# First attention: token-wise projection with turned keys and queries, and dummy matmuls between its units

## The chip, the cores and the metric

The program runs on the eight cores of one Trainium2 chip, each working on 2 of the 16 batch rows. The cores exchange nothing. The metric is the device time in microseconds (us) of the slowest core. A core has five engines with instruction streams of their own: PE (TensorE, matmuls), DVE (VectorE), ACT (ScalarE), POOL (GpSimd) and SP (SyncE, which here only starts transfers). Each executes its stream in order and waits on semaphores that the others raise. Matmuls write PSUM banks, and the other engines read them.

## The reference, cut to what matters

Two layers, each of attention, a second mixing block and a feed-forward block, with a layer norm behind each of the six. The change touches only the first attention (D = 256, 16 heads in 4 key groups, T = 128 tokens, head half DH = 16):

```python
q = (x @ Wq).reshape(B, T, H, 2 * DH).transpose(0, 2, 1, 3)
k = (x @ Wk).reshape(B, T, KV, 2 * DH).transpose(0, 2, 1, 3)
v = (x @ Wv).reshape(B, T, KV, 2 * DH).transpose(0, 2, 1, 3)
q1, q2 = (q[..., :DH], q[..., DH:])        # k1, k2 alike
# _rope: o1 = x1*c - x2*s ; o2 = x1*s + x2*c over neighbouring pairs, on q1, q2, k1, k2
a1 = softmax(q1 @ k1.T * scale + causal mask)     # a2 alike
lam = exp(sum(lambda_q1*lambda_k1)) - exp(sum(lambda_q2*lambda_k2)) + LAMBDA_INIT
out = einsum((a1 - lam * a2), v)           # then group norm, affine, @ Wo
x = layernorm(x + out)
x = layernorm(x + xattn(ctx, ctx, x, ssm_kernel, D, 8))   # the long convolution
```

## The kernel before, in words

The whole kernel is one straight program per engine: five functions at the end of `program` list, by hand, what each engine does in which order. `banks` are the eight PSUM banks of 512 fp32 columns.

**Projections** (`projections0`). The two rows of the batch are cut into `NW` = 5 items each: keys, and four query groups. For an item, PE multiplies 256 weight columns (128 projected columns and 128 "partner" columns, in which the two members of each rotated pair are swapped) by the transposed tokens: 4 matmuls of 128 columns (L325), result with heads on the partitions and tokens along the row. DVE multiplies it by the cosine and sine tables (`rotate`, L261) and adds the halves (`add`, L268). `mask_keys` (L273) makes the zero-padded key tile `kz` of the two head halves. Items 0 to 2 come before the first unit; the others stand in units 0 to 5 by the table `items`; the values (`project_values`, L334) stand in unit 6. The number `lam` and the tile `sign` are computed on DVE (L286 to L296), in front of and behind the first maximum.

**Units** (`heads0`). There are 8 units (2 batch rows x 4 query groups), numbered k = 0 to 7. Unit k passes through: PE scores (L460, two matmuls that lay the causal mask, then L468, four small matmuls), DVE row maximum over 1024 scores (L407), ACT eight exponentials of 128 x 128 (L400), DVE reciprocal (L427) and factor (L437, `recip` times `sign`, both in SBUF), POOL scaling of 1024 columns (L390), DVE difference of the two halves (L447, `a_diff`, both inputs in SBUF), PE turn of the difference (L480, four transposes), DVE or ACT copy of the turned tile (L411). The score tiles are two, so the scores of unit k + 2 wait for the exponentials of unit k: the first mask matmul for four of them, the second for all eight. In the loops of DVE and PE the steps of three units lie behind each other: round k does the maximum of k, reciprocal and factor of k - 1, difference of k - 2, turn of k - 3. 

**Around it.** POOL builds the products of the context (`pool_pairs`, L683, four of 1024 columns) and adds `D` to the kernel rows (`pool_rows`, L668). SP waits for the latter, writes the rows to DRAM (`c_rows_dram`), reads them back as the 2 MB Toeplitz tile `c_toep`, and starts the weights of the first expert block behind it. After unit 7 come the convolution's matmuls (L697, L698), which need `c_toep` and the pairs, the values (L487), the group-norm statistics (L552), the output projection, and then the rest of the two layers.

`keep_clock(n)` (L1903) issues n matmuls of 128 x 128 ones that nobody reads.

Of the kernel before, what the change touches and what calls it, by code (L numbers as in the profile page):

```python
# [191 lines left out]
def projections0(nc, m, env, inp):  # L192

    bank = env["bank"]
    Q, kz, V, sign = (env[n] for n in ("Q", "kz", "V", "sign"))
    w, K, rot = env["p0_w"], env["p0_K"], env["p0_rot"]
    NW = REP0 + 1
    ITEMS = B * NW  # L200
# [15 lines left out]
    lam = m.sem("p0_lam")  # L216
    projected = m.sem("p0_projected")
    v_projected = m.sem("p0_v_projected")
    v_done = m.sem("p0_v_done")
    roped = m.sem("p0_roped")  # L220
    added = m.sem("p0_added")
    kz_done = m.sem("p0_kz_done")

    def columns(n):

        return slice(2 * n * P, min(2 * n + 2, 2 * NW + 1) * P)

    def load(sp, n):
        w_src = inp["a0_w"].rearrange("k p n -> p k n")
        sp.dma_start(w[:, :, columns(n)], w_src[:, :, columns(n)]).then_inc(w_in[n], 16)  # L230
# [12 lines left out]

    def sync_rest(sp):
        sp.dma_start(lam_in[:, :, :].rearrange("p a d -> p (a d)"), inp["lambdas"].partition_broadcast(P))\
            .then_inc(lam_in_done, 16)
        for n in range(3, NW + 1):
            load(sp, n)

    def act(act):  # L250
        act.wait_ge(lam, 2)
        nc.scalar.activation(lam_exp[:, :], lam_sum[:, :], ACT.Exp).then_inc(lam, 1)

    def rotate(dve, i):
# [9 lines left out]
    def add(dve, i):
        b, n = divmod(i, NW)
        dve.wait_ge(roped, i + 1)
        out = K[:, b, :] if n == 0 else Q[:, b, n - 1, :]
        nc.vector.tensor_tensor(out, rot[:, i % 2, 0, :], rot[:, i % 2, 1, :], ALU.add).then_inc(added, 1)  # L268

    def mask_keys(dve, b):  # L270

        dve.wait_ge(added, b * NW + 1)
        nc.vector.tensor_tensor(kz[:, b, :, :], K[:, b, :].unsqueeze(1).broadcast_to([P, 2, T]),  # L273
                                row_mask[:, :].unsqueeze(2).broadcast_to([P, 2, T]), ALU.mult).then_inc(kz_done, 1)

    def dve_first(dve):
        rotate(dve, 0)
        add(dve, 0)
        mask_keys(dve, 0)
        for i in range(1, EARLY):  # L280
            rotate(dve, i)
            add(dve, i)
# [2002 lines left out]
```

## Time and profile before

| | us |
|---|---|
| Time, median of 3 runs | 225.61 (224.35 to 225.74) |
| The profiled execution's own time | 223.66 |
| Its span on the slowest core (core 3) | 221.9 |
| Spans of the 8 cores | 216.2 to 221.9 |
| Busy on core 3: PE, DVE, POOL, ACT | 194.4, 172.0, 122.6, 108.7 |

The profile shows one execution. Times in it count from the first instruction of a core. "Idle before" names what ended an engine's wait. The granted clock is 1.00 at TensorE's full 2.4 GHz and 0.50 at 1.2 GHz. It is averaged over a stretch, so a value between the two means that the clock changed within it. Before the first record of the clock (10.2 us on core 3) the views print 1.00 whatever the clock was.

### The profile page before, as it was taken

The page shows a single profiled execution, that of the slowest core. Times are in us where ns is not written, and L with a number is a line of the kernel's source. Part 1 is how long each engine was busy: PE and PEld are TensorE (multiplying, and loading weights), DVE is VectorE, ACT ScalarE, POOL GpSimd, SP SyncE. Part 2 cuts the span into 40 slices and gives each one's busy share as a digit, 9 for nine tenths or more (in the row PEclk, how much of TensorE's full clock was granted, in tenths as well). Part 3 has the DMA queues.
Part 4 walks back from the last instruction along what each step waited for, and adds up shares of the span by engine and source line. Part 5 has one row for each costly group of instructions (what it writes and reads, how often), then busy time and mean ns, then how long its engine had stood idle before and what let it go on. Part 6 is the DMA issues. An engine that isn't in the chain of part 4 may idle for free.

```text
span 221.9 us, 4089 instructions; the slowest of 8 cores (216.2 to 221.9 us)
## 1 busy us (share of the span) xinstructions
PE 194.4 (88%) x1322; PEld 169.9 (77%) x1322; DVE 172.0 (78%) x401; ACT 108.7 (49%) x363; POOL 122.6 (55%) x130
## 2 busy tenths in 40 slices
PE   7895999989956999999998989999999998659881
PEld 6752666667846999998787979999999997637760
DVE  0498589884489549766967899999998978699874
ACT  2026669877622074308341776876876845131020
POOL 3285366766585618906943368667686752156221
PEclk9998599999996799999999999999999999988996
DMA  5771898000699820566740434977977000000001
GB/s 118 218 197 34 210 280 309 7 3 0 190 272 285 275 98 1 120 184 223 204 153 0 104 135 142 291 221 260 328 210 260 4 0 4 0 0 0 0 3 47
DMA packets 19845, 29.90 MB, mean 135 GB/s; under 512 B 3024, under 2 KB 9456, under 8 KB 19824
## 3 DMA queue, kind: packets, MB, share of 16 engines
q1 hardware_dynamic: 19824, 29.64, 44.7%
q8 instruction: 11, 0.18, 0.3%
q14 instruction: 10, 0.08, 0.1%
HBM read 29.34 MB, written 0.29 MB: 134 GB/s over the span
## 4 chain that ended last, share of the span: by engine, by line
PE 38%; DVE 25%; DMA 15%; POOL 9%; issue 8%; SPq 3%; ACT 2%; DVEq 0%; POOLq 0%
DMA a_wv_raw<-in_a_wv 9%; PE scores L92 8%; PE scores L468 4%; DMA p_lam_in<-in_lambdas 3%; PE bank L325 3%; PE bank L757 3%; POOL m_w_lo L857 3%; DVE a_w_full L1149 3%; DMA m_w_raw<-in_m_w 3%; PE scores L81 3%; PE bank L1014 2%; DVE X L144 2%; PE bank L1409 2%; POOL ln_rstd L172 2%; PE scores L460 1%
## 5 line engine op out<-in xcount | busy, mean ns | idle before, releaser
L400 ACT ACTIVATE a_probs<-scores,a_negmax 128x128 f32<-128x128 f32 x64 | 22.5, 384 | 8.4 <-DVE a_negmax L407 8.4
L857 POOL TENSOR_TENSOR m_w_lo<-m_w_raw,m_w_hi 128x1024 fp32r<-128x1024 f32 x8 | 19.0, 2380 | 10.9 <-ACT m_w_hi L849 10.5
L390 POOL TENSOR_TENSOR a_scaled<-a_probs,a_factor 128x1024 f32<-128x1024 f32 x8 | 17.5, 2183 | 12.2 <-DVE a_factor L437 12.2
L1174 POOL TENSOR_TENSOR a_w_lo<-a_w_full,a_w_hi 128x512 fp32r<-128x512 f32 x16 | 21.3, 1334 | 3.7 <-ACT a_w_hi L1164 3.6
L172 POOL TENSOR_TENSOR ln_rstd<-ln_var_eps,minus_half 128x1 f32<-128x1 f32 x12 | 6.9, 585 | 27.7 <-DVE ln_var_eps L132 27.6
L1246 POOL TENSOR_TENSOR a_normed<-a_probs,a_recip 128x256 f32<-128x256 f32 x16 | 11.4, 711 | 18.5 <-DVE a_recip L1307 18.4
L1149 DVE TENSOR_TENSOR a_w_full<-a_w_raw 128x512 f32<-128x512 f32 x16 | 18.9, 1179 | 0.4 <-DMA a_w_raw<-in_a_w 0.4
L1267 ACT ACTIVATE a_probs<-scores,a_negmax 128x128 f32<-128x128 f32 x32 | 11.5, 364 | 15.3 <-DVE a_negmax L1296 15.3
L1903 PE MATMUL scores<-ones 128*128 128x128 f32 x112 | 16.0, 292 | 1.1 <-DVE ones L2054 1.1
L325 PEld LDWEIGHTS bank<-p_xT,p_w 128*128 128x128 f32 x80 | 13.5, 257 | 4.2 <-DMA p_w<-in_a_w 2.2
L325 PE MATMUL bank<-p_xT,p_w 128*128 128x128 f32 x80 | 15.2, 357 | 1.2 <-DMA p_w<-in_a_w 0.9
L1903 PEld LDWEIGHTS scores<-ones 128*128 128x128 f32 x112 | 15.0, 206 | 1.2 <-DVE ones L2054 1.1
L92 PE MATMUL scores<-XTh,m_w_hi 128*128 128x256 f32 x64 | 13.9, 299 | 0.9 <-DVE m_hid L972 0.7
L1182 POOL TENSOR_TENSOR a_wv_lo<-a_wv_full,a_wv_hi 128x256 fp32r<-128x256 f32 x16 | 14.4, 900 | 0.0
L184 ACT ACTIVATE XTh<-bank 128x256 fp32r<-128x256 f32 x6 | 2.3, 384 | 24.6 <-PE bank L178 24.3
L400 ACT ACTIVATION_READ_ACCUMULATOR a_probs<-scores,a_negmax 128x1 f32 x64 | 14.3, 224 | 0.0
L92 PE MATMUL scores<-XTh,a_w_hi 128*128 128x256 f32 x64 | 14.1, 301 | 0.0
L972 DVE TENSOR_TENSOR m_hid<-m_act_g,scores 128x256 f32<-128x256 f32 x16 | 6.2, 414 | 9.1 <-ACT m_act_g L898 9.0
L92 PE MATMUL scores<-XTh,a_w_lo 128*128 128x256 f32 x64 | 12.9, 283 | 0.0
L1206 DVE TENSOR_TENSOR a_o_lo<-a_o_full,a_o_hi 128x256 fp32r<-128x256 f32 x16 | 12.9, 807 | 0.0
L468 PE MATMUL scores<-p_kz,p_Q 32*128 32x256 f32 x64 | 12.5, 460 | 0.4
L92 PE MATMUL scores<-XTl,a_w_hi 128*128 128x256 f32 x64 | 12.9, 282 | 0.0
(245 smaller groups left out, 623.2 us busy)
## 6 DMA issues: line engine op xcount, KB each, us to landing
a_w_raw<-in_a_w SPq DMA_DIRECT2D x16, 512.0 KB, 5.4
m_w_raw<-in_m_w SPq DMA_DIRECT2D x8, 512.0 KB, 6.8
a_wv_raw<-in_a_wv SPq DMA_DIRECT2D x8, 512.0 KB, 6.4
a_o_raw<-in_a_wo SPq DMA_DIRECT2D x16, 256.0 KB, 4.4
c_toep<-c_rows_dram SPq DMA_DIRECT2D x1, 2048.0 KB, 13.3
m_w_down<-in_m_down SPq DMA_DIRECT2D x8, 256.0 KB, 5.9
p_w<-in_a_w SPq DMA_DIRECT2D x5, 256.0 KB, 5.6
n_wo<-in_a_wo SPq DMA_DIRECT2D x1, 512.0 KB, 4.3
```

Of the source, the lines that this page charges most:

```text
L92: last = nc.tensor.matmul(out, weights[i](n), x[k](n), start=(i == k == n == 0), stop=(k == 1 and n == tiles - 1))
L325: last = nc.tensor.matmul(proj_ps[i % 2][:, half * T:(half + 1) * T], w[:, dt, c], xT[:, dt, tokens(b)], start=(dt == 0), stop=(dt == DT - 1))
L390: nc.gpsimd.tensor_tensor(scaled[:, u % 2, :, :], probs[:, u % 3, :, :], factor[:, u % 2, :].unsqueeze(2).broadcast_to([P, R, T]), ALU.mult)\
L400: nc.scalar.activation(probs[:, k % 3, r, :], s_all[k % 2][:, r * T:(r + 1) * T], ACT.Exp, bias=negmax[:, k % 2, r:r + 1], accum_out=sums[ ...
L468: nc.tensor.matmul(banks[h][:, i * 2 * T:(i + 1) * 2 * T], Q[c, b, j, :], kz[c, b, :, :].rearrange("p r s -> p (r s)"), start=False, stop= ...
L857: nc.gpsimd.tensor_tensor(w_lo[:, e % RING, :, :], w_raw[:, e % RAW, :, :], w_hi[:, e % RING, :, :].bitcast(F32), ALU.subtract).then_inc(w ...
L1149: nc.vector.tensor_tensor(w_full[:, h % 2, :, :], w_raw[:, h % RAW, :, 0, :], w_raw[:, h % RAW, :, 1, :], ALU.mult)\
L1174: nc.gpsimd.tensor_tensor(w_lo[:, h % RING, :, :], w_full[:, h % 2, :, :], w_hi[:, h % RING, :, :].bitcast(F32), ALU.subtract).then_inc(wl ...
L1182: nc.gpsimd.tensor_tensor(wv_lo[:, c % 2, dt, :], wv_full[:, dt, :], wv_hi[:, c % 2, dt, :].bitcast(F32), ALU.subtract).then_inc(wvlo_done, 1)
L1206: nc.vector.tensor_tensor(o_lo[:, h % RING, :], o_full[:, h % 2, :], o_hi[:, h % RING, :].bitcast(F32), ALU.subtract).then_inc(olo_done, 1)
L1267: nc.scalar.activation(probs[:, k % 2, b, :], scores_of(k)[:, b * T:(b + 1) * T], ACT.Exp, bias=negmax[:, k % 2, b:b + 1], accum_out=sums[ ...
L1903: nc.tensor.matmul(banks[2][:, 0:P], env["ones"][:, :], env["ones"][:, :], start=True, stop=True)
```

## The change

PE now multiplies the transposed tokens (stationary) by the weights (moving): the result has tokens on the partitions and 768 projected columns along the row, in one group of 512 (`project`, 2 matmuls) and one of 256 (`project_rest`, 2 matmuls, the last query group and the values) for each batch row. There are no partner columns. DVE rotates in three parts of 256, 256 and 128 columns (`rope`): times the sine table into `p_swapped`, times the cosine table in place in PSUM, then additions of each half with the swapped half of the other, which also place the keys of the two head halves into zeroed tiles (6 additions in part 0, 2 in parts 1 and 2). PE turns the six 128-column tiles with the identity (`turn`, 3 transposes each), and ACT copies them to `p_kq` (`act_copy`, 384 columns) and the values to `V` (`act_values`, 128 columns). The scale of the scores is now in the key half of the table.

The six steps of batch row 1 stand in units 0 to 3. From unit 4 on PE issues 3 dummy matmuls between the scores and the turn. At the start there are 9 instead of 6, and 5 more stand before the first turn. The `lam` chain is later, and its last three instructions are on POOL (`pool_sign`). POOL's four pair products are reordered, the last one behind its fifth scaling. The tables and the identity are loaded from ACT's queue.

```diff
-        sp.dma_start(trig[:, :, :], inp["trig"]).then_inc(const_in, 16)
-        sp.dma_start(row_mask[:, :], inp["row_mask"]).then_inc(const_in, 16)
+        sp.dma_start(w[:, 0, 0:WIDE], inp["a0_w"][0]).then_inc(w_in[0], 16)
+        sp.dma_start(xT[:, 0, :, :], inp["xT"][0]).then_inc(x_in[0], 16)
+        sp.dma_start(w[:, 1, 0:WIDE], inp["a0_w"][1]).then_inc(w_in[1], 16)
+        sp.dma_start(w[:, :, WIDE:WIDE + REST], inp["a0_w_rest"]).then_inc(rest_in, 16)
+        sp.dma_start(xT[:, 1, :, :], inp["xT"][1]).then_inc(x_in[1], 16)
...
+    def rope(dve, b, i):
...
+        nc.vector.tensor_tensor(groups(swapped[:, 0:width], i), groups(source(i), i), table(1, i), ALU.mult)\
+            .then_inc(times_sin, 1)
+        dve.wait_ge(times_sin, n + 1)
+        nc.vector.tensor_tensor(groups(source(i), i), groups(source(i), i), table(0, i), ALU.mult)\
+            .then_inc(times_cos, 1)
+        dve.wait_ge(times_cos, n + 1)
...
+        if i == 0:
+            for a in range(2):
+                for h in range(2):
...
+                    last = nc.vector.tensor_tensor(*heads, ALU.add)
...
+        for a in range(2):
+            last = nc.vector.tensor_tensor(halves_of(out, a), halves_of(source(i)[:, start:width], a),
+                                           halves_of(swapped[:, start:width], 1 - a), ALU.add)
...
+    def project(pe, b):
         pe.wait_ge(x_in[b], 16)
+        if b:
+            pe.wait_ge(roped, ROPES * (b - 1) + ROPED[1])
+        for dt in range(DT):
+            pe.wait_ge(w_in[dt], 16)
+            last = nc.tensor.matmul(wide_ps[:, 0:WIDE], xT[:, b, dt, :], w[:, dt, 0:WIDE],
+                                    start=(dt == 0), stop=(dt == DT - 1))
...
+    def turn(pe, b, part):
+        pe.wait_ge(roped, ROPES * b + (ROPED[b] if part == 0 else ROPED[2]))
+        if b == part == 1:
+            pe.wait_ge(copied, 3)
...
+    def act_copy(act, b, part):
+        act.wait_ge(turned, 2 * b + part + 1)
...
-        pe.wait_ge(p0["kz_done"], b + 1)
-        pe.wait_ge(p0["added"], b * p0["rows"] + j + 2)
+        pe.wait_ge(p0["copied"], 2 * b + (1 if j == 0 else 2))
...
             if u == 0:
-                pe.wait_ge(env["ident_in"], 16)
+                pe.wait_ge(p0["copied"], 2 * B)
...
+        if h % NP == 0:
+            pe.wait_ge(paired, LB * (h // NP + 1))
...
         def _(act):
-            pr["act"](act)
+            pr["act_load"](act)
+            pr["act_copy"](act, 0, 0)
+            pr["act_copy"](act, 0, 1)
+            pr["act_values"](act, 0)
             for k in range(h0["units"]):
                 h0["act"](act, k)
+                if k == 0:
+                    pr["act_lambda"](act)
+                if k in (1, 2):
+                    pr["act_copy"](act, 1, k - 1)
+                if k == 2:
+                    pr["act_values"](act, 1)
...
             for k in range(h0["units"] + 2):
                 h0["dve_max"](dve, k)
                 if k == 0:
+                    pr["dve_lambda"](dve)
+                if k < 3:
+                    pr["rope"](dve, 1, k)
                 h0["dve"](dve, k)
...
+            keep_clock(9)
+            pr["project"](pe, 0)
+            pr["project_rest"](pe, 0)
+            keep_clock(5)
+            pr["turn"](pe, 0, 0)
             for k in range(h0["units"]):
                 h0["pe_scores"](pe, k)
+                if k == 0:
+                    pr["turn"](pe, 0, 1)
+                    pr["project"](pe, 1)
+                    pr["project_rest"](pe, 1)
+                if k in (2, 3):
+                    pr["turn"](pe, 1, k - 2)
+                if k >= 4:
+                    h0["pe_free"](pe)
+                    keep_clock(3, 7)
                 h0["pe"](pe, k)
```

PE's stream from the scores of unit 5 to the turn of its round, before (L325 is a projection item, L480 the turn of a difference):

```order
L460 MATMUL scores<-causal,ident_b 128x512 [waits a0_exped,p0_added,p0_kz_done]
L460 MATMUL scores<-causal,ident_b 128x512 [waits a0_exped]
L468 MATMUL scores<-p_kz,p_Q 128x256 x2
L468 MATMUL scores<-p_kz,p_Q 128x256 [waits a0_scored] x2
L325 MATMUL bank<-p_xT,p_w 128x128 [waits p0_roped,p0_x_in1,p0_w_in4]
L325 MATMUL bank<-p_xT,p_w 128x128 x3
L480 MATMUL bank<-ident,a_diff 128x128 [waits a0_diff_done,a0_dT_done]
L480 MATMUL bank<-ident,a_diff 128x128 x3
```

The same engine now, from the scores of unit 3 (L490, L498) to the scores of unit 4 and the dummies (L1937) behind them:

```order
L490 MATMUL scores<-causal,ident_b 128x512 [waits a0_exped,p0_copied]
L490 MATMUL scores<-causal,ident_b 128x512 [waits a0_exped]
L498 MATMUL scores<-p_kq 128x256 x2
L498 MATMUL scores<-p_kq 128x256 [waits a0_scored] x2
L361 MATMUL bank<-ident,p_rows 128x128 [waits p0_copied,p0_roped]
L361 MATMUL bank<-ident,p_rows 128x128 x2
L510 MATMUL bank<-ident,a_diff 128x128 [waits a0_diff_done,p0_copied]
L510 MATMUL bank<-ident,a_diff 128x128 x3
L490 MATMUL scores<-causal,ident_b 128x512 [waits a0_exped,p0_copied]
L490 MATMUL scores<-causal,ident_b 128x512 [waits a0_exped]
```

The four projection matmuls of each unit are gone; in round 3 the last turn of the keys and queries and the first turn of a difference now wait for ACT's copies (`p0_copied`), which stand behind the exponentials of units 1 and 2.

POOL's stream from the pair products to the scalings, before:

```order
L683 TENSOR_TENSOR c_pairs<-c_C 128x8x128 [waits c0_c_in] x2
L668 TENSOR_TENSOR c_kernel_rows<-c_kernel_rows,c_d_rows 16x1 [waits c0_rows_in]
L683 TENSOR_TENSOR c_pairs<-c_C 128x8x128 [waits c0_c_in] x2
L542 TENSOR_SCALAR n_gain<-n_gn_w 128x4 [waits n0_w_in]
L543 TENSOR_SCALAR n_offset<-n_gn_b 128x4
L390 TENSOR_TENSOR a_scaled<-a_probs,a_factor 128x1024 [waits a0_factor_done] x2
```

And now:

```order
L717 TENSOR_TENSOR c_pairs<-c_C 128x8x128 [waits c0_c_in]
L313 MEMSET sign 128x4 [waits p0_lam]
L314 TENSOR_TENSOR p_lam_dif<-p_lam_exp 128x1
L316 TENSOR_SCALAR sign<-p_lam_dif 128x4 [waits p0_lam]
L717 TENSOR_TENSOR c_pairs<-c_C 128x8x128 [waits c0_c_in]
L702 TENSOR_TENSOR c_kernel_rows<-c_kernel_rows,c_d_rows 16x1 [waits c0_rows_in]
L717 TENSOR_TENSOR c_pairs<-c_C 128x8x128 [waits c0_c_in]
L576 TENSOR_SCALAR n_gain<-n_gn_w 128x4 [waits n0_w_in]
L577 TENSOR_SCALAR n_offset<-n_gn_b 128x4
L421 TENSOR_TENSOR a_scaled<-a_probs,a_factor 128x1024 [waits a0_factor_done] x2
L421 TENSOR_TENSOR a_scaled<-a_probs,a_factor 128x1024 [waits a0_diff_done,a0_factor_done] x3
L717 TENSOR_TENSOR c_pairs<-c_C 128x8x128 [waits c0_c_in]
```

The three instructions of the sign wait for `p0_lam`, which ACT raises behind the exponentials of unit 0; two pair products and the kernel rows now stand behind that wait, and the fourth product stands behind the scaling of unit 4.

## Rows read from the trace of the kernel before

**Rows 1.** The view of all cores: span, mean granted clock.
```profile
core 3: 221.9 us, clock 0.954
...
core 6: 216.2 us, clock 0.971
```

**Rows 2.** Chain of waits, 0 to 80 us, core 3: start, us, what.
```profile
12.05 1.78 DVE p_lam_prod L286
...
32.99 0.43 PE scores L460 x2
33.42 0.68 PE scores L468 x4
...
34.11 0.74 PE scores L468 x4
34.84 1.09 PE bank L325 x8
35.93 0.44 PE bank L480 x4
...
50.96 0.43 PE scores L697 x2
...
78.66 0.67 PE scores L1903 x6
```

**Rows 3.** Windows, core 3: length, busy us (count) of PE, PEld, DVE, ACT, POOL, clock, DMA.
```profile
18.00:20.00 2.00, 0.93 (x6) 0.43 (x6) 1.97 (x4) 0.10 (x2) 0.69 (x3) 1.00 0.04 5
20.00:22.00 2.00, 1.95 (x10) 1.00 (x7) 1.38 (x6) 1.86 (x11) 0.84 (x1) 0.61 0.05 4
...
26.00:28.00 2.00, 1.95 (x9) 0.84 (x8) 1.30 (x5) 0.00 (x0) 1.19 (x1) 0.68 0.86 238
```

**Rows 4.** Timeline of PE, core 3: start, us, engine, line, operation.
```profile
1.05 2.93 PE L1903 MATMUL scores<-ones 128*128 128x128 f32 x12 [1.05 <-DVE ones L2054]
...
7.01 3.61 PE L325 MATMUL bank<-p_xT,p_w 128*128 128x128 f32 x16 [0.62 <-DMA p_w<-in_a_w]
```

**Rows 5.** Timeline of DVE, core 3.
```profile
11.12 0.88 DVE L268 TENSOR_TENSOR p_Q<-p_rot 128x128 f32<-128x128 f32 x1
...
13.95 1.21 DVE L407 TENSOR_REDUCE a_negmax<-scores 128x8 f32<-128x1024 f32 x1
...
18.23 0.41 DVE L261 TENSOR_TENSOR p_rot<-bank,p_trig 128x256 f32<-128x256 f32 x1
...
45.17 0.89 DVE L552 BATCH_NORM_STATS2 n_stats<-bank 128x6 f32<-128x128 f32 x4 [0.98 <-PE bank L487]
...
46.89 2.00 DVE L447 TENSOR_TENSOR a_diff<-a_scaled 128x512 f32<-128x512 f32 x1
```

**Rows 6.** Groups of instructions by line and form, DVE: busy, mean ns.
```profile
L552 DVE BATCH_NORM_STATS2 n_stats<-bank 128x6 f32<-128x128 f32 x8 | 1.8, 285 | 2.1 <-PE bank L487 2.1
```

**Rows 7.** Timeline of DVE, core 6.
```profile
40.75 0.89 DVE L552 BATCH_NORM_STATS2 n_stats<-bank 128x6 f32<-128x128 f32 x4 [0.98 <-PE bank L487]
```

**Rows 8.** Timeline of POOL, core 3.
```profile
9.94 3.82 POOL L683 TENSOR_TENSOR c_pairs<-c_C 128x1024 f32<-128x1024 f32 x2 [7.32 <-DMA c_C<-in_c_ctx]
...
37.58 2.28 POOL L390 TENSOR_TENSOR a_scaled<-a_probs,a_factor 128x1024 f32<-128x1024 f32 x1 [1.09 <-DVE a_factor L437]
...
46.45 1.90 POOL L390 TENSOR_TENSOR a_scaled<-a_probs,a_factor 128x1024 f32<-128x1024 f32 x1 [0.50 <-DVE a_factor L437]
```

**Rows 9.** Timeline of ACT, core 3.
```profile
36.14 0.37 ACT L400 ACTIVATE a_probs<-scores,a_negmax 128x128 f32<-128x128 f32 x1 [0.47 <-DVE a_negmax L407]
...
38.80 0.24 ACT L400 ACTIVATION_READ_ACCUMULATOR a_probs<-scores,a_negmax 128x1 f32 x1
...
45.65 0.64 ACT L703 ACTIVATE c_Y<-scores 128x512 f32<-128x512 f32 x1
```

**Rows 10.** DMA issues, core 3: KB each, median us to landing.
```profile
c_toep<-c_rows_dram SPq DMA_DIRECT2D x1, 2048.0 KB, 13.3
...
c_rows_dram<-c_kernel_rows SPq DMA_DIRECT2D x1, 23.9 KB, 4.1
```

More of the change, by code:

```diff
@@ L216, in projections0 @@
     lam = m.sem("p0_lam")
+    zeroed = m.sem("p0_zeroed")
     projected = m.sem("p0_projected")
-    v_projected = m.sem("p0_v_projected")
-    v_done = m.sem("p0_v_done")
[L220 to L230, printed above, removed]
@@ L264, in add @@
[L264 to L274, printed above, removed]
@@ L276, in dve_first, with source, table @@
[L276 to L282, printed above, removed]
+    def source(i):
+        ps = rest_ps if i == 2 else wide_ps
+        lo, hi = PARTS[i]
+        return ps[:, lo:hi]
+    def table(kind, i):
+        if i == 0:
+            return trig[:, kind, :, :].unsqueeze(2).broadcast_to([P, 2, 2 * KV0, DH0])
+        n = (PARTS[i][1] - PARTS[i][0]) // DH0
+        return trig[:, kind, 1:2, :].broadcast_to([P, n, DH0])
@@ L284, in dve_lambda, with dve_zero @@
+    def dve_zero(dve):
+        nc.vector.memset(rows[:, :, 0:2, :], 0.0).then_inc(zeroed, 1)
     def dve_lambda(dve):
@@ L329, in project_values @@
-    def project_values(pe):
-        pe.wait_ge(w_in[NW], 16)
-        pe.wait_ge(roped, ITEMS)
-        for b in range(B):
-            for dt in range(DT):
-                last = nc.tensor.matmul(v_ps[:, b * P:(b + 1) * P], xT[:, dt, tokens(b)], w[:, dt, columns(NW)],
-                                        start=(dt == 0), stop=(dt == DT - 1))
-        last.then_inc(v_projected, 1)
-    items = {0: [3], 1: [4], 2: [5, 6], 3: [7], 4: [8], 5: [9]}
-    return dict(sync=sync, sync_rest=sync_rest, act=act, rotate=rotate, add=add, mask_keys=mask_keys,
-                dve_first=dve_first, dve_lambda=dve_lambda, dve_sign=dve_sign, dve_values=dve_values,
-                pool_const=pool_const, project=project, project_values=project_values, items=items, early=EARLY,
-                kz_done=kz_done, added=added, v_done=v_done, lam=lam, rows=NW)
+        if b:
+            pe.wait_ge(roped, ROPES * (b - 1) + ROPED[1])
@@ new lines, in turn @@
+    def turn(pe, b, part):
+        if b == part == 0:
+            pe.wait_ge(env["ident_in"], 16)
+        pe.wait_ge(roped, ROPES * b + (ROPED[b] if part == 0 else ROPED[2]))
+        if b == part == 1:
+            pe.wait_ge(copied, 3)
+        out = turned_ps[b][part]
+        for n in range(3):
+            last = nc.tensor.transpose(out[:, n * T:(n + 1) * T], rows[:, b, 3 * part + n, :], ident[:, :])
+        last.then_inc(turned, 1)
+    def act_copy(act, b, part):
+        act.wait_ge(turned, 2 * b + part + 1)
+        nc.scalar.copy(kq[:, b, 3 * part:3 * part + 3, :].rearrange("p n t -> p (n t)"),
+                       turned_ps[b][part][:, 0:3 * T]).then_inc(copied, 1)
@@ L2054, in _ @@
             nc.vector.memset(env["ones"][:, :], 1.0).then_inc(env["ones_set"], 1)
-            pr["dve_first"](dve)
-            pr["dve_lambda"](dve)
+            pr["dve_zero"](dve)
+            for i in range(3):
+                pr["rope"](dve, 0, i)
             for k in range(h0["units"] + 2):
```

194 lines of the change are left out of this document (98 added, 96 removed).

## Prediction

> **What bounds the kernel now.** First the view of all cores [rows 1]: core 3 ends last, at 221.9 us, core 6 at 216.2. Then the first statistics behind the attention's units (L552): 45.17 on core 3 [rows 5] and 40.75 on core 6 [rows 7]. The difference of 4.4 us at this point is 5.7 at the end. Later work starts on semaphores and not at fixed times, so I take what the attention gains or loses as passed on one to one; in the two cores it was slightly more.
>
> Then the chain of waits [rows 2]. From about 20 to 41 us it lies on PE alone. A unit is there 0.43 (mask) + 0.68 + 0.74 (scores) + 1.09 (a projection item) + 0.44 (turn) = 3.38 us, without a gap. ACT's share of a unit is 36.14 to 39.04, 2.90 with its tail [rows 9], so it waits for PE. Behind unit 7 the chain goes over POOL's scaling (1.90) and DVE's difference, which takes 2.00 where POOL had just started [rows 5, 8]: it began to compute only when POOL was done at 48.35, and ended at 48.89. I call this the block: a DVE instruction with both inputs in SBUF that meets a running POOL instruction. The first sum of lambda, 1.78 for 32 columns beside POOL's products, shows it too [rows 2, 8]; `rotate`, which reads PSUM and SBUF, took 0.41 beside the running products, and `add`, which reads SBUF only, 0.88 [rows 5].
>
> Last, the windows [rows 3]: core 3 had PE busy 0.93 of 2.00 us between 18 and 20, and the granted clock fell from 1.00 to 0.61 in the next window (2.4 to 1.2 GHz within it) and was back by 28. Every PE step in between took double.
>
> **The change, part by part**, as a walk on core 3 at the full clock.
>
> Start. The third transfer on SP's queue is weights before and after. Its data let the second item start at 7.01 [rows 4]. The 512-column matmuls go at the price of L697, where one of 256 columns (two records) takes 0.43 [rows 2]: 0.86 each, so projection 0, whose second matmul waits for that transfer, ends at about 7.8. Bounds: half of that, since L697's moving side may overlap its load better than I think, and double, 1.7, if the clock is still at 1.2 GHz, as it was for the items of 7.01 (3.61 for two where one costs 1.09 later [rows 2, 4]).
>
> `rope` part 0: two products of 256 columns at 0.41, 0.46 with the hand-over [rows 5], and six additions of 32 or 64 columns. The nearest row is L552: four instructions of 128 columns without a wait between them took 0.89, although one alone takes 0.285 [rows 5, 6]. They overlap, 0.22 apart at most; shorter ones I take at 0.12 (between nothing and 0.22), 0.8 with the tail. Part 0 ends at 7.8 + 0.9 + 0.8 = 9.5. PE meanwhile does the second group (0.86) and 5 dummies (0.67 for three, so 1.1 [rows 2]) and is free at about 10.0. Turn 0.33 (three quarters of 0.44), ACT copy 0.5 (0.64 for 512 columns [rows 9]), scores 1.85: the first maximum starts at 12.8 instead of 13.95 [rows 5]. Bounds: 12.2 to 15.
>
> The Trainium skill, page "VectorE: DVE Perf Modes", section "The DRAIN you can't avoid", says that the next DVE operation doesn't start until the pipe is empty and that leaving semaphores out saves nothing. By it the six additions of part 0 would cost their whole durations, some 0.5 us more, and the sum would be 0.5 us later. The measured row has them overlap (0.89 against 4 x 0.285), and the row decides.
>
> Units 0 to 3. Exponentials of unit 0: 14.1 to 16.9. The lambda exponential stands behind them, so POOL's sign is done at 17.8, and two products and the gains (1.91 each [rows 8], 0.6 in all for the rows and gains) keep POOL busy until 22.2. PE: second turn 13.15, projection of batch row 1 (1.72 + 0.86) until 15.75, scores of unit 1 until 17.6. DVE: part 0 of row 1 behind it, maximum 17.65 to 18.8 (1.15), part 1 until 20.2. The factor of unit 0 then has both inputs in SBUF and meets POOL's third product: blocked from 20.4 to 21.9. Behind it in DVE's queue stand the maximum of unit 2 (22.0 to 23.1), part 2, the factor of unit 1 and the difference of unit 0 (24.4 to 25.0). ACT: exponentials of unit 2 from 23.2 to 26.0, and only then the copy of the last keys and queries, 26.5. PE's first turn of a difference waits for it, and the scores of unit 4 behind that turn: 27.0, and those of unit 5 one period later.
>
> Units 4 to 7. Without the item a unit on PE is 1.85 + 0.67 (dummies) + 0.44 = 2.96, just above ACT's 2.90. Scores of unit 5: 27.0 + 2.96 = 29.96 against 32.99 before [rows 2], **-3.0**. Units 5 and 6 gain 0.42 each, **-0.8**. The last product (1.91) lies between POOL's scalings of units 4 and 5, and the factor of unit 5 is ready during it: blocked 1.3 us, and the maximum of unit 7 stands behind: **+1.3**. POOL's last scalings at 2.28 follow each other closely, and the last difference is blocked as before; their slack returns **-0.4**. Sum at the full clock: -2.9.
>
> The clock. Between 20.2 and 26.5 PE has in this walk only the scores of unit 3 (1.85) and two turns of keys and queries (0.67), a smaller share than in the window ahead of the fall before [rows 3]. So I expect the clock to fall here too, about where the last items were slow before. The dummies start only at unit 4, too late. The price: the units 4 and 5 at double PE time would be 2.96 each, of which up to half lies in the waits of 20.2 to 26.5. I take **+1.5** (between 0 and 3.0). Total -1.4.
>
> Hidden parts. The Toeplitz tile is later: the kernel rows are done at 19.9 instead of soon after the first two products (13.76 [rows 8]), the way through DRAM takes 4.1 and the tile 13.3 [rows 10], so 37.3. The convolution starts at 39.4 in this walk, 2.1 us of cover; if the units went faster than that, it would be the next wait, and nothing below 37.3 could be gained. The first expert weights stand behind it on SP with several us to spare. ACT's queue takes two transfers that nobody else waits behind. Fewer weight bytes and 2 KB rows instead of 1 KB can only help; I count nothing.
>
> **The rivals.**
> 1. The clock holds. For it: PE has no single gap of over 2 us in the walk, and the start is more closely filled than before, where it was slow until 10 us. Against: the share above. -2.9, that is 222.7.
> 2. The clock holds and the blocks don't occur, because the factor comes just before or after POOL's products. Then the maximum of unit 2 is 1.3 earlier and the last block is gone, capped by the Toeplitz tile at 37.3. -4.8, that is 220.8. Against: it needs both.
> 3. Slower: the clock falls already during the start (waits for the second weight group and for `rope`), so that dummies, turn, both projections and the scores of units 0 and 1 run at 1.2 GHz. These are 0.86 + 1.1 + 0.33 + 1.85 + 0.33 + 2.58 + 1.85 = 8.9 us of PE work on the path; half of it doubled is +4. -1.4 + 4 = +2.6, that is 228.2. For it: the slow items at 7.01 [rows 4]. It decides from 3.7 us of added PE time ahead of the maximum of unit 1: then the sum is +2.3, over 1%.
> 4. The change doesn't shorten anything: `rope` is as long as `rotate`, `add` and `mask_keys` were, and DVE's order sets units 0 to 3; with the clock's full price of 3.0 the result is +0.1, 225.7. For it: DVE is on the walk at four of its turns.
>
> **How the numbers follow.** The sum was made against the profiled execution's 223.66 us, which is 0.9% below the median of 225.61. -1.4 us of 223.66 is -0.6%, in the median's terms 224.2. I give this case 0.40, with a range of its own from 222.7 to 225.7; rivals 1 to 4 have 0.25, 0.10, 0.13 and 0.12. A measurement of this kernel can tell about 1% from no change (below 223.35 or above 227.9). Faster: rivals 1 and 2, and 0.10 of the main case, 0.45. Slower: rival 3, 0.13. Same: 0.42. The range that leaves out 2 in 10 goes from 221.0 to 227.6: it takes in the bounds of the start and of the clock's price, and part of rival 3.
>
> **What would show it.** First maximum at 12.8 (start). Projection matmuls of 512 columns at 0.86. The factor of unit 0 as a DVE instruction of over 1 us beside POOL's third product, the factor of unit 5 beside the fourth. The period of the maxima from unit 4 on near 2.96. A granted clock of 0.50 for some us after 23 on core 3. The first statistics at about 43.5 instead of 45.17. The Toeplitz tile landed by 38. It is wrong if the clock stays at 1.00 throughout the units, if the maximum of unit 3 comes before 23, or if the convolution waits for its tile.

## The result, and the profile after

| | before | changed |
|---|---|---|
| median of four executions | 224.98 us | 228.06 us |
| lowest to highest, 243.44 of the changed kernel left out | 224.31 to 225.74 | 227.32 to 228.33 |
| ratio to before, 95% interval | | 1.0125, 1.0065 to 1.0185 |
| profiled execution | 223.66 us | 227.79 us |
| its first statistics behind the units, over the cores | 40.75 to 45.72, mean 43.76 | 45.30 to 48.28, mean 46.59 |

The changed kernel is 1.25% slower, 2.8 us. In its execution of 243.44 us four cores had a lower granted clock (0.78 to 0.85), so the ratio goes by the other three, whose median is 227.79. The prediction was 224.2 us, with a range to 227.6, so the time lies outside, by little; the sign is the other one. In the two profiled executions the first statistics (L552 before, L586 now) come 2.8 us later in the mean of the cores, and the mean span of the cores is 2.8 us longer too (222.6 against 219.8): the whole loss lies ahead of the statistics, in the mean nothing was lost or won behind them.

The view of all cores (us of the span, mean granted clock), where [rows 1] had 221.9 and 216.2:

```profile
core 1: 224.3 us, clock 0.931
...
core 5: 224.6 us, clock 0.958
```

The start, from the timeline of core 5 (start us, us, engine, line, form; in brackets the idle time ahead and what ended it). It answers to [rows 4] and to the first maxima in [rows 5]:

```profile
4.71 1.02 PE L338 MATMUL bank<-p_w,p_xT 128*128 128x512 f32 x2
6.90 1.13 PE L338 MATMUL bank<-p_w,p_xT 128*128 128x512 f32 x2 [1.16 <-DMA p_w<-in_a_w]
```

```profile
8.06 0.42 DVE L275 TENSOR_TENSOR p_swapped<-bank,p_trig 128x256 f32<-128x256 f32 x1 [6.52 <-PE bank L338]
8.52 0.43 DVE L278 TENSOR_TENSOR bank<-bank,p_trig 128x256 f32<-128x256 f32 x1
8.99 0.48 DVE L290 TENSOR_TENSOR p_rows<-bank,p_swapped 128x32 f32<-128x32 f32 x4
9.39 0.35 DVE L297 TENSOR_TENSOR p_rows<-bank,p_swapped 128x64 f32<-128x64 f32 x2
...
13.11 1.23 DVE L438 TENSOR_REDUCE a_negmax<-scores 128x8 f32<-128x1024 f32 x1 [0.74 <-PE scores L498]
...
20.71 1.16 DVE L468 TENSOR_TENSOR a_factor<-a_recip,sign 128x8 f32<-128x8 f32 x1
21.79 1.21 DVE L438 TENSOR_REDUCE a_negmax<-scores 128x8 f32<-128x1024 f32 x1
...
24.75 1.22 DVE L438 TENSOR_REDUCE a_negmax<-scores 128x8 f32<-128x1024 f32 x1
...
41.00 1.25 DVE L468 TENSOR_TENSOR a_factor<-a_recip,sign 128x8 f32<-128x8 f32 x1
```

The first maximum is at 13.11 (12.69 to 13.52 over the cores, 12.20 to 15.44 before), the factors of units 0 and 5 are blocked by POOL's products, and the maximum of unit 3 is at 24.75. Up to here everything runs within 0.4 us of the walk. Then comes the difference. The windows of core 1, with the columns of [rows 3] (busy us and count of each engine, granted clock, DMA share, GB/s):

```profile
18.00:20.00 2.00, 1.95 (x12) 0.74 (x10) 1.86 (x3) 0.64 (x4) 2.00 (x3) 1.00 0.00 0
20.00:22.00 2.00, 0.78 (x5) 0.38 (x4) 1.93 (x6) 2.00 (x13) 2.00 (x3) 1.00 0.04 12
22.00:24.00 2.00, 1.64 (x7) 0.69 (x7) 1.93 (x6) 1.53 (x8) 2.00 (x3) 0.67 0.65 165
24.00:26.00 2.00, 1.98 (x7) 0.93 (x7) 1.67 (x4) 2.00 (x12) 1.78 (x2) 0.50 1.03 176
26.00:28.00 2.00, 1.45 (x6) 1.00 (x6) 1.34 (x4) 1.98 (x11) 1.85 (x2) 0.50 0.82 165
28.00:32.00 4.00, 3.95 (x15) 2.13 (x14) 0.98 (x1) 1.47 (x9) 1.13 (x1) 0.50 0.98 229
32.00:36.00 4.00, 3.95 (x15) 2.33 (x16) 1.59 (x5) 2.90 (x16) 2.28 (x1) 0.50 1.02 332
36.00:40.00 4.00, 4.00 (x18) 2.51 (x17) 2.57 (x5) 1.97 (x11) 1.18 (x1) 0.53 0.83 304
```

The granted clock falls to 0.50 (1.2 GHz) behind a window in which PE was busy 0.78 of 2.00 us, and it stays there for 17.1 us, though PE is filled from 28 on. On the other cores it falls between 19.8 and 24.8 and is back after 10.2 to 17.1 us. Before, the cores had 3.4 to 10.2 us of it. The chain of waits of core 1 over this stretch, where [rows 2] has a unit of 3.38:

```profile
23.10 2.90 ACT a_probs L431 x16
...
26.02 0.49 ACT p_kq L366
...
26.55 1.12 PE bank L510 x4
...
32.56 0.85 PE bank L510 x4
33.42 0.85 PE scores L490 x2
34.27 1.20 PE scores L498 x4
...
35.48 1.26 PE scores L498 x4
36.73 1.58 PE bank L1937 x6
...
41.37 0.87 PE bank L1937 x6
42.24 0.44 PE bank L510 x4
42.67 0.43 PE scores L490 x2
43.11 0.68 PE scores L498 x4
...
43.79 0.75 PE scores L498 x4
```

A unit at 1.2 GHz takes PE 0.85 + 0.85 + 1.20 + 1.26 + 1.58 = 5.75 us, without a gap, and all of it is on the chain, against 3.15 at 2.4 GHz (the last five lines, and the maxima of 41.41 and 44.56 on this core) and 2.96 in the walk. The dummies are 1.58 of it.

### The profile page after: what moved, and what is told of

It reads as the page before. It is cut to its first block, busy times and chain, and to the rows that moved or that the text cites. A ratio compares the mean times of both kernels' runs of the same rounds, so it can differ in the third digit from the quotient of the medians.

```text
span 224.3 us, 4052 instructions; the slowest of 8 cores (220.0 to 224.6 us)
## 1 busy us (share of the span) xinstructions
PE 196.8 (88%) x1302; PEld 167.9 (75%) x1302; DVE 168.5 (75%) x408; ACT 110.7 (49%) x369; POOL 122.8 (55%) x133
## 4 chain that ended last, share of the span: by engine, by line
PE 54%; DVE 21%; POOL 10%; issue 8%; DMA 3%; ACT 2%; SPq 1%; DVEq 0%; POOLq 0%
PE scores L92 16%; PE scores L498 5%; PE bank L1049 5%; PE scores L81 4%; PE bank L1444 3%; DMA p_w<-in_a_w_rest 3%; DVE X L144 2%; POOL ln_rstd L172 2%; POOL m_w_lo L892 2%; PE bank L510 2%; DVE a_w_full L1184 2%; POOL a_normed L1281 2%; PE bank L1937 2%; PE scores L490 2%; PE bank L792 2%
## 5 line engine op out<-in xcount | busy, mean ns | idle before, releaser
L431 ACT ACTIVATE a_probs<-scores,a_negmax 128x128 f32<-128x128 f32 x64 | 22.5, 380 | 10.2 <-DVE a_negmax L438 10.0
L1281 POOL TENSOR_TENSOR a_normed<-a_probs,a_recip 128x256 f32<-128x256 f32 x16 | 11.4, 711 | 19.7 <-DVE a_recip L1342 19.6
L1937 PE MATMUL scores<-ones 128*128 128x128 f32 x128 | 18.6, 297 | 1.1 <-DVE ones L2097 1.1
L438 DVE TENSOR_REDUCE a_negmax<-scores 128x8 f32<-128x1024 f32 x8 | 9.8, 1224 | 12.1 <-PE scores L498 12.1
L1937 PEld LDWEIGHTS scores<-ones 128*128 128x128 f32 x128 | 17.5, 211 | 1.3 <-DVE ones L2097 1.1
L498 PE MATMUL scores<-p_kq 32*128 32x256 f32 x64 | 14.6, 531 | 0.4
L498 PEld LDWEIGHTS scores<-p_kq 32*128 32x128 f32 x64 | 6.3, 228 | 8.9 <-PE scores L498 4.6
L92 PE MATMUL scores<-XTl,a_w_hi 128*128 128x256 f32 x64 | 12.8, 282 | 0.0
L92 PE MATMUL scores<-XTh,a_w_lo 128*128 128x256 f32 x64 | 12.8, 282 | 0.0
L933 ACT ACTIVATE m_act_g<-scores 128x256 f32<-128x256 f32 x16 | 6.0, 381 | 13.4 <-PE scores L92 13.1
## 6 DMA issues: line engine op xcount, KB each, us to landing
c_toep<-c_rows_dram SPq DMA_DIRECT2D x1, 2048.0 KB, 12.8
```

The lines of the kernel that those rows point to most:

```text
L92: last = nc.tensor.matmul(out, weights[i](n), x[k](n), start=(i == k == n == 0), stop=(k == 1 and n == tiles - 1))
L431: nc.scalar.activation(probs[:, k % 3, r, :], s_all[k % 2][:, r * T:(r + 1) * T], ACT.Exp, bias=negmax[:, k % 2, r:r + 1], accum_out=sums[ ...
L498: nc.tensor.matmul(banks[h][:, i * 2 * T:(i + 1) * 2 * T], kq[c, b, 2 + j, :], kq[c, b, 0:2, :].rearrange("p r s -> p (r s)"), start=False ...
L1281: nc.gpsimd.tensor_tensor(normed[:, k % 2, :, :], probs[:, k % 2, :, :], recip[:, k % 2, :].unsqueeze(2).broadcast_to([P, B, T]), ALU.mult)\
L1937: nc.tensor.matmul(banks[at][:, 0:P], env["ones"][:, :], env["ones"][:, :], start=True, stop=True)
```

## The experiments

Theory A: what the changed kernel loses is the long stretch at 1.2 GHz, begun by PE's waits between 19.9 and 26.4. Rival B: the new order costs by itself (DVE's blocks, the wait for the last copy, dummies in the way). Ratios are to the kernel before, measured beside each run on the same chip; "cold" is the time at 1.2 GHz between 8 us and the first statistics. These two columns are read from one profiled execution of each kernel, and that of before is the one of the table above.

| run | ratio, 95% interval | cold us, by core | first statistics, mean of the cores |
|---|---|---|---|
| before | 1 | 3.4 to 10.2 | 43.76 |
| changed | 1.0125, 1.0065 to 1.0185 | 10.2 to 17.1 | 46.59 |
| e1 | 0.9931, 0.9888 to 0.9974 | 0 | 42.13 |
| e2 | 1.0210, 1.0157 to 1.0263 | 23.9 to 27.3 | 49.49 |
| e3 | 0.9962, 0.9921 to 1.0003 | 3.4 to 13.7 | 44.66 |
| e4 | 1.0111, 1.0066 to 1.0156 | 13.6 to 17.1 | 46.45 |
| e5 | 0.9910, 0.9868 to 0.9953 | 0 | 41.21 |
| e6 | 0.9862, 0.9792 to 0.9931 | 0 | 40.72 |
| e7 | 1.0022, 0.9981 to 1.0064 | 6.8 to 10.2 | 45.29 |
| e8 (before, filled) | 0.9893, 0.9845 to 0.9940 | 0, two cores 3.4 and 10.3 | 43.30 |

### e1: dummies in PE's waits of units 1 to 4

```diff
             for k in range(h0["units"]):
+                if k == 3:
+                    keep_clock(3, 5)
                 h0["pe_scores"](pe, k)
+                if k == 2:
+                    keep_clock(3, 5)
...
                 if k in (2, 3):
                     pr["turn"](pe, 1, k - 2)
+                if k == 3:
+                    keep_clock(8, 5)
```

> Only dummy matmuls are added, into PE's three waits between 18 and 27 us: 3 ahead of the turn of batch row 1's first part, 3 ahead of the scores of unit 3, 8 ahead of the first turn of a difference. Theory A (what the changed kernel loses is the long stretch at 1.2 GHz, which the waits of PE from 19.9 to 26.4 begin): the granted clock stays at 1.00 until at least 30 us on most cores, the maxima of units 3 to 7 follow each other 3.0 to 3.2 us apart, the first statistics of core 5 start near 42.3 instead of 46.08, and the time falls by 3 to 4 us to about 224. Rival B (the new order costs: the two blocks of DVE by POOL, the copy behind ACT's exponentials, the wait of the scores behind it): these stay as they are, the time stays within 0.5 us of 227.8 or rises by the dummies that stand in the way (up to 0.5).

Measured 223.15 us, 1.9% less than the changed kernel by the two ratios, 4.4 us. The windows of core 1 again:

```profile
20.00:22.00 2.00, 1.87 (x16) 1.48 (x14) 1.97 (x5) 2.00 (x13) 2.00 (x3) 1.00 0.09 20
22.00:24.00 2.00, 1.88 (x11) 0.92 (x12) 1.90 (x8) 1.53 (x9) 1.91 (x2) 1.00 0.00 0
24.00:26.00 2.00, 2.00 (x19) 1.95 (x18) 1.99 (x4) 2.00 (x13) 1.87 (x1) 1.00 0.56 135
26.00:28.00 2.00, 1.90 (x13) 0.92 (x11) 1.09 (x3) 2.00 (x13) 1.90 (x2) 1.00 0.85 158
```

The clock stays at 1.00 through the units on all eight cores, and the statistics come 6.3 us earlier on this core, 4.5 in the mean, with nothing removed from the program and 14 dummies added (timelines of core 1, the changed kernel, then this one):

```profile
48.28 0.89 DVE L586 BATCH_NORM_STATS2 n_stats<-bank 128x6 f32<-128x128 f32 x4 [1.15 <-PE bank L521]
```

```profile
41.93 0.89 DVE L586 BATCH_NORM_STATS2 n_stats<-bank 128x6 f32<-128x128 f32 x4 [0.74 <-PE bank L521]
```

Theory A holds, and rival B can't explain it: blocks, copy and order are the same in both.

### e2: no dummies in units 4 to 7

```diff
-                if k >= 4:
-                    h0["pe_free"](pe)
-                    keep_clock(3, 7)
```

> The dummy matmuls of units 4 to 7 are left out (3 per unit, 0.86 us at 2.4 GHz and 1.58 at 1.2). Theory A: the clock falls at the same place as in the changed kernel, between 20 and 25 us; a cold unit is 4.2 us on PE instead of 5.75, a warm one goes by ACT's 2.9 instead of 3.15, but the stretch at 1.2 GHz gets longer by one or two units, since PE has less work in it; these cancel in part: 225.5 to 228. Rival B2 (the dummies are only in the way, and the clock would come back without them as soon): two cold units 1.5 us shorter each and three warm ones 0.25, so 3.8 us less, 224.0.

Measured 230.33 us, slower than both theories had it. The clock falls at the same place (20.4 to 24.8) and does not come back ahead of the convolution. Windows of core 0, same columns:

```profile
34.00:38.00 4.00, 3.95 (x16) 1.95 (x14) 2.21 (x6) 2.54 (x15) 1.92 (x2) 0.50 1.01 364
38.00:42.00 4.00, 3.95 (x16) 1.68 (x14) 2.21 (x5) 2.55 (x15) 3.99 (x2) 0.50 0.11 44
42.00:46.00 4.00, 3.95 (x15) 2.49 (x15) 2.21 (x6) 2.55 (x15) 2.28 (x1) 0.50 0.00 0
```

A cold unit is 4.36 us (maxima at 31.44, 35.80, 40.16, 44.52), near the 4.2 expected, but all four stay cold. So the dummies of the change earn some 1.9 us net (1.0210 against 1.0125; the two intervals overlap at their ends, and the statistics differ by 2.9), by ending a stretch which they don't prevent.

### e3: the first turn of a difference doesn't wait for the last copy

```diff
             if u == 0:
-                pe.wait_ge(p0["copied"], 2 * B)
```

(with the `if` taken out as well)

> The first turn of a difference no longer waits for the last copy of keys and queries (the scores of unit 5 still do). It starts at 24.8 instead of 26.4 us and the scores of unit 4 at about 25.8 instead of 27.3; they then wait for the second half of unit 2's exponentials. PE's longest wait falls from 1.84 to about 0.9 us. Theory A: if the clock falls anyway, the units behind are 1.0 to 1.5 us earlier and the time is 226.5; if the shorter wait is enough for the clock to hold, 223. Rival B (the wait for the copy is no more than slack, since ACT's exponentials of unit 3 set what follows): no change, 227.8.

Measured 225.41 us, between the two numbers of theory A: the cold stretch is shorter (3.4 us on core 1, 6.8 on cores 3 and 5, 10.2 to 13.7 on the others), and the wait was no slack. Where the clock came back at once, the maximum of unit 4 stands 3.74 behind that of unit 3, against 4.16 in e1.

### e4: POOL's four products ahead of lambda's sign

```diff
             cv["pool_pairs"](pool, 0, 0)
-            pr["pool_sign"](pool)
             cv["pool_pairs"](pool, 1, 0)
             cv["pool_rows"](pool)
             cv["pool_pairs"](pool, 0, 1)
+            cv["pool_pairs"](pool, 1, 1)
+            pr["pool_sign"](pool)
...
-                if k == 5:
-                    cv["pool_pairs"](pool, 1, 1)
```

> POOL multiplies all four products of the convolution in one go, ahead of lambda's sign (from 10 to 17.8 us), instead of waiting 5.5 us for lambda with three of them behind it. No block of DVE by the third and the fourth product any more: the factor of unit 0 takes 0.2 instead of 1.16 us, that of unit 5 0.2 instead of 1.25; lambda's own product meets POOL instead and takes up to 1.8. Rival B (the blocks are what the change loses): 1.0 to 1.5 us less, 226.5, with the same clock. Theory A: the blocks cost 0.5 each at most, since ACT and, once cold, PE set the pace behind them, 227.3; the granted clock falls as before and the stretch from the maximum of unit 3 to that of unit 7 stays at 17 to 19 us.

Measured 227.60 us, 0.1% below the changed kernel: no difference that can be measured. The blocks are gone (timeline of core 0):

```profile
20.69 0.17 DVE L468 TENSOR_TENSOR a_factor<-a_recip,sign 128x8 f32<-128x8 f32 x1
20.77 1.22 DVE L438 TENSOR_REDUCE a_negmax<-scores 128x8 f32<-128x1024 f32 x1
...
25.32 1.23 DVE L438 TENSOR_REDUCE a_negmax<-scores 128x8 f32<-128x1024 f32 x1 [1.50 <-PE scores L498]
```

The maximum of unit 2 is 1.1 us earlier in the mean of the cores, that of unit 3 waits 1.50 for PE, which is cold, and comes where it came (25.22 against 25.23). That of unit 7 is 0.5 us earlier, the statistics 0.1. As theory A had it, the blocks are slack while PE sets the pace.

### e7: dummies in the longest wait only

```diff
                 if k in (2, 3):
                     pr["turn"](pe, 1, k - 2)
+                if k == 3:
+                    keep_clock(8, 5)
```

> The changed kernel with dummies in one wait only, the longest: 8 ahead of the first turn of a difference (24.5 to 26.4). Theory A1 (the clock falls because PE has too little work over the whole stretch from 18 to 26, so each of the waits counts): the waits of 20 to 22 are left, and on the cores where the clock fell before 23 (0, 1, 2, 3, 6, 7) it falls again; only cores 4 and 5, where it fell at 24.8, may hold: about 226.5 for the slowest core, first statistics of 45 to 46 where it falls. Theory A2 (one wait of 1.8 us is what does it): the clock holds on all cores, as with 14 dummies: 223.2.

Measured 225.39 us. The clock falls on all eight cores, between 19.7 and 22.8. Timeline of core 3, where it fell at 22.8:

```profile
20.55 0.55 PE L361 MATMUL bank<-ident,p_rows 128*128 128x128 f32 x3 [0.68 <-DVE p_rows L297]
20.94 0.38 PE L490 MATMUL scores<-causal,ident_b 128*128 128x512 bf16 x1
22.18 0.39 PE L490 MATMUL scores<-causal,ident_b 128*128 128x512 bf16 x1 [0.87 <-ACT a_probs L431]
22.50 2.32 PE L498 MATMUL scores<-p_kq 32*128 32x256 f32 x8
24.75 0.90 PE L361 MATMUL bank<-ident,p_rows 128*128 128x128 f32 x3
25.45 3.62 PE L1937 MATMUL bank<-ones 128*128 128x128 f32 x16
```

So A1: the short waits of units 2 and 3 are enough to start it. Once cold, the 8 dummies take 3.62 us instead of 1.95 and delay the scores of unit 4 (its maximum is 1.0 us later than in the changed kernel, in the mean), but the stretch ends after 6.8 to 10.2 us instead of 10.2 to 17.1.

### e8: the kernel before with its waits filled

```diff
             for i in range(pr["early"]):
                 pr["project"](pe, i)
+                if i < 2:
+                    keep_clock(2)
             for k in range(h0["units"]):
                 h0["pe_scores"](pe, k)
+                if k == 0:
+                    keep_clock(3, 5)
                 for i in pr["items"].get(k, []):
                     pr["project"](pe, i)
+                if k == 1:
+                    keep_clock(8, 5)
```

> The kernel before with dummies in its own waits: 2 behind the first and the second projection item, 3 behind the scores of unit 0, 8 behind the item of unit 1. It tells what the clock cost there (3.4 to 10.2 us at 1.2 GHz between 8 and 27), and so what the restructuring is worth by itself. Theory A: the clock holds behind unit 1 on all cores, the first statistics come near 40.5 to 41.5 (core 6, with only 3.4 us of it, had 40.75), the time falls by 2 to 4 us: 222.5. In that case the restructuring brings nothing at the full clock, since its own first statistics were at 42.1 with the clock held. Rival: the start's waits for weights keep the clock down however they are filled, and the time stays at 225.3, within 0.7.

Measured 223.03 us, 1.1% under before. On the six cores whose clock held, the first statistics come at 41.49 to 43.25, 42.08 in the mean; cores 5 and 6 waited for weights at the start (3.02 us on core 5, ahead of its third item) and were cold there:

```profile
11.74 2.08 PE L325 MATMUL bank<-p_xT,p_w 128*128 128x128 f32 x8 [3.02 <-DMA p_w<-in_a_w]
```

So the kernel before also lost to its clock, about 2.4 us, and at the full clock the two kernels reach the statistics at the same time: 42.08 here, 42.13 in e1. In the order in which it was built the change is worth nothing there.

Where its gain goes is seen in the maxima, in the mean of the cores (six of them here): e1 is ahead at unit 1 (18.07 against 18.95), behind at unit 2, where the block is (21.83 against 21.20), and behind at unit 4, where the turn waits for the last copy (28.95 against 28.41). The dummies of e8 can be in the way at its start; how much is not shown.

### e5 and e6: both, and the products first

e5 is e3 with 3 dummies ahead of the turn of batch row 1, 3 ahead of the scores of unit 3 and 3 behind the first turn of a difference. e6 adds the edit of e4.

> Both at once: the first turn of a difference doesn't wait for the last copy, and dummies stand in PE's waits (3 ahead of the turn of batch row 1, 3 ahead of the scores of unit 3, 3 behind the first turn of a difference, none in the place of the wait that is gone). Theory A with this wait as slack beside it: the clock holds as in the run with 14 dummies (first statistics near 42.1) and the maximum of unit 4 comes 3.74 us behind that of unit 3, as in the run with the early turn on a core whose clock was back, instead of 4.16: 0.4 less than the run with 14 dummies, 222.8. If the clock doesn't need the 8 dummies but only the first 6, the same. Rival: the 8 dummies were what held it, and without them the clock falls at 25 on some cores: 224.5.

> The run before in this group, with POOL's four products ahead of lambda's sign. With the clock held, the blocks of DVE by POOL's third and fourth product should count, as they did not while PE was cold: the maximum of unit 2 at 20.7 instead of 21.8, that of unit 7 3.15 behind unit 6's instead of 3.59. Theory A with the blocks as the next term: 0.4 for the last one and up to 0.6 for the first, 221.9. Rival: ACT's exponentials (22.2 at the end of unit 1's) set unit 3 anyway, so that only 0.4 comes: 222.4.

Measured 223.16 and 221.84 us. The clock holds with these 9 dummies, without the 8 of e1 and without the wait that they filled; which of the 9 it needs was not tried. The maximum of unit 4 is 3.36 behind unit 3's. With a warm PE the first block of e4 counts: unit 3's maximum is 0.6 us earlier in the mean of the cores, those of units 4 to 6 and the statistics 0.5. The last one moves the maximum of unit 7 (3.15 behind unit 6's instead of 3.59), but that 0.4 does not reach the statistics. The ratios, 0.9862 (0.9792 to 0.9931) for e6, don't tell e5 and e6 apart. e6 is faster than both kernels of the case. Its statistics come 1.4 us ahead of those of e8 (40.72 against 42.08): so much the new projection brings with both waits out of its way, though the kernel before was not reordered in the same manner, and in the time e6 can't be told from e8 (0.9893).

The units of e6 wait for PE. DVE of core 0, with the maxima of units 3 to 5:

```profile
24.24 1.22 DVE L438 TENSOR_REDUCE a_negmax<-scores 128x8 f32<-128x1024 f32 x1 [0.23 <-PE scores L498]
...
27.67 1.23 DVE L438 TENSOR_REDUCE a_negmax<-scores 128x8 f32<-128x1024 f32 x1 [1.13 <-PE scores L498]
...
30.82 1.23 DVE L438 TENSOR_REDUCE a_negmax<-scores 128x8 f32<-128x1024 f32 x1 [0.51 <-PE scores L498]
```

### e9, e10: fewer unit dummies once the clock is held

```diff
-                    keep_clock(3, 7)
+                    keep_clock(2, 7)
```

(e9; e10 leaves the three lines of e2 out of e6)

> The kernel with filled waits, early turn and products first, with 2 dummies in each of the units 4 to 7 instead of 3. There PE is without a gap again and sets the period, 3.15 us. If a dummy is worth the 0.29 us that 3 cost together 0.86, the period falls to 2.9, which is also ACT's share of a unit, and the time by 4 x 0.25 = 1.0 us, to about 220.8. Rival: the clock falls within the units, since PE has less work in them, and the time rises to 224 or more.

> The same kernel without any dummies in units 4 to 7 (those in the waits of units 2 to 4 stay). PE's work in a unit is 2.3 of ACT's 2.9 us. If the clock holds by itself once it is not lost ahead of unit 4, the time is as with 2 dummies or 0.2 less, 220.6. If it doesn't (the unit dummies are what keeps it), it falls in unit 5 or 6, a cold unit is 4.37 us as in the run without dummies, and the time is 224 to 227.

Ratios 0.9863 (0.9804 to 0.9922) and 0.9886 (0.9833 to 0.9938), neither to be told from e6. In e9 the period is 3.0 to 3.1 and the statistics come at 40.68, against 41.08 in e12 and 40.72 in e6. In e10 the clock held through the units on seven cores and fell on core 7 for 3.4 us (37.8), with PE busy far less than when it stayed cold in e2 (core 0):

```profile
30.00:34.00 4.00, 3.46 (x21) 1.70 (x19) 3.43 (x6) 3.83 (x23) 3.28 (x2) 1.00 0.06 18
34.00:38.00 4.00, 2.96 (x16) 1.74 (x17) 3.56 (x8) 3.74 (x21) 2.73 (x2) 1.00 0.00 0
```

Of the 1.0 to 1.2 us expected, at most 0.4 show at the statistics (40.65 in e10) and nothing in the time. Whether that is lost behind the statistics or only too small beside the spread of the executions stays open.

### e11, e12: the changed kernel and e6 again

> The changed kernel once more, beside the others on one chip. By its first measurement 228 us, ratio 1.012 to before; the clock falls between 19.8 and 24.8 on every core and is back after 10 to 17 us. Theory A expects this of every execution, since PE's waits ahead of it don't come from a transfer and so don't vary; if the first profile was an exception, the cold stretch will be absent on some cores and the ratio near 1.00.

> The kernel with filled waits, early turn and products first once more, in more rounds: 221.8 us, ratio 0.986 to before; the clock stays at 1.00 from unit 1 to the end of the units, and the first statistics start at 40.3 to 41.7 us.

On another chip: 229.75 us, ratio 1.0124 (1.0071 to 1.0177), cold for 13.6 to 17.1 us in the units of every core; and 223.85 us, ratio 0.9865 (0.9823 to 0.9906), no cold time in the units. Both results stand.

## Why the prediction was wrong

**The step that failed** is the price of the clock: "The price: the units 4 and 5 at double PE time would be 2.96 each, of which up to half lies in the waits of 20.2 to 26.5. I take **+1.5** (between 0 and 3.0)." The fall and its place were right, and none of the signs of being wrong that it names came. The price is 4.4 us by e1 against the changed kernel (4.46 at the statistics), outside the stated bounds:
- The sum. Two units at 2.96 more each are 5.9, and with up to half of it covered 3.0 to 5.9 are left. The +1.5 and the upper bound of 3.0 don't follow from the sentence in front of them; by its own terms it would have held the measured 4.4.
- The cover. The waits of 20.2 to 26.5 hide most of what the scores of unit 3 lose, but nothing of units 4 and 5, since they end before these begin. From 26.5 on PE is alone on the chain. In the mean of the cores the maxima of units 3 to 6 are 0.4, 2.2, 4.1 and 4.4 us behind those of e1: two units pay nearly all of it.
- The length. The cold time is 10.2 to 17.1 us, against 3.4 to 10.2 before, and on the worst cores it reaches a third unit: on core 1 the maxima of units 4 to 6 are 2.3, 4.9 and 6.4 us behind those of e1 (31.02, 36.77, 41.41 against 28.74, 31.89, 35.04).
- The unit itself was nearly right: 5.75 - 3.15 = 2.6 us are lost in a cold one, dummies included, with no slack on ACT or DVE to take it.

**The base** was off as well, by 1.4 us: the walk went down core 3 of before, whose statistics at 45.17 held a cold stretch of its own, while the mean of the cores is 43.76.

The walk's end at full clock, 45.17 - 2.9 = 42.27, was right (e1: 42.13), but partly by luck: the period was 0.2 us too short for three units, and the last block was priced at 1.3 and moved the maximum of unit 7 by 0.4. Most of the -2.9 was core 3's clock coming back and not the shorter projection: with its waits filled the kernel before reaches the statistics on core 3 at 43.25 (e8), 1.9 of the 2.9.

2.9 from the price and 1.4 from the base are 4.3 us; the miss, from -0.6% to +1.25%, is 4.2.

Point by point:
- Start: first maximum predicted at 12.8, measured 12.69 to 13.52. The two matmuls of 512 columns of batch row 1 take 1.72 us on core 5, until the next group starts, 0.86 each, as priced. `rope` part 0: six additions 0.75 us in all, 0.8 priced. By the rule that the prediction took from the Trainium skill, page "VectorE: DVE Perf Modes", section "The DRAIN you can't avoid", they would have run one behind the other; this trace has four of 184 ns in 0.48 us, so it disagrees. The same section adds that a next operation which is not held starts earlier, and with that the trace agrees.
- Units 0 to 3: maximum of unit 1 predicted 17.65, measured 18.02; of unit 2 22.0 and 21.79; of unit 3 25.0 and 24.75; the last copy ends at 26.33, predicted 26.5; the scores of unit 4 start at 27.28, predicted 27.0.
- Blocks: at 20.71 (1.16 us, end at POOL's 21.84) and 41.00 (1.25, end at 42.2), as predicted. Their price was too high. The first moves the maximum of unit 2 by 1.1 us (1.3 in rival 2), the last that of unit 7 by 0.4 where 1.3 was priced. e4 shows that they cost nothing in the time here, and e6 that with a warm PE only the first reaches the statistics. The row of `rotate` beside the products is not that of 18.23, when the last one was ending, but one at 10.66 with 0.42, so the reading stands.
- Period of 2.96 for a warm unit: 3.15, since three dummies take 0.87 behind the scores, where [rows 2] has 0.67.
- Toeplitz tile: issued at 21.5 and landed 13.4 us later, at 34.9, where 37.3 was predicted: the rows were through DRAM in 1.5 us and not in 4.1. It was never waited for, as said.
- Later part: what the statistics lose or gain comes back at the end nearly one to one (+2.8 and +1.25%; e1 -1.6 and -0.7%; e6 -3.0 and -1.4%). e2, e3 and e7 ended 1 to 2 us better than that, and so did e8 (-0.5 and -1.1%), whose profile has two cold cores.
- Rivals: rival 1, the clock holds, 222.7: e1 is this case and comes out at 0.9931 x 225.6 = 224.0, higher by the base. Rival 3 had the sign and nearly the size (228.2), but by luck, since it has another place: the clock was at 1.00 from 6.8 us at the latest to 19.8, and fell at units 2 and 3. Rival 4 had the time at 225.7 and missed it, but its condition, that the change doesn't shorten anything, is what e8 and e1 show up to the statistics at the full clock (42.08 and 42.13).

## What to carry to other kernels

Where a change takes PE work away, walk through the kernel at the full clock, then look for the first stretch in which PE mostly waits: dummies belong into those waits, ahead of the fall. In the later units they only shorten what is already lost. A cold stretch is to be priced by its own units (all PE work on the chain, dummies included, here 5.75 us against 3.15), and only waits that lie beside those units can be taken off. The base must not be one core's walk where the clock differs from core to core: compare at one clock, and see what each of the two kernels would be with it held.

## What the runs showed of the hardware

- The clock fell with no wait of PE over 0.9 us between 15 us and the fall (e7, core 3, fall at 22.8: 0.68 and 0.87). The Trainium skill, page "TensorE: Matmul & The Clock Gate", section "A second HAM failure mode: psum-queue depth-cycling", tells of another kernel where frequent short idles between groups of matmuls made the clock swing; this trace agrees that two such waits can be enough, though here it fell and came back once.
- A busy PE did not bring the clock back by itself. In e2 PE was busy 3.95 of 4.00 us in window after window at 0.50 and stayed there up to 27.3 us; in e10 it was busy 3.46 and 2.96 of 4.00 at 1.00 and stayed there on seven of eight cores. The busy share of the records alone does not tell which way it goes.
- Not all records double at half clock: the scores of a unit go from 1.42 to 2.46, the masks from 0.43 to 0.85, a dummy group from 0.87 to 1.58.
